# Layer 0's result bias as an 89th row of the second expert product

### What is the reference?

```python
scores = xf @ gate_w.T + gate_b + bias
top_scores, top_idx = jax.lax.top_k(scores, TOP_K)
gates = jax.nn.softmax(top_scores, axis=-1)
comb = jnp.sum(jax.nn.one_hot(top_idx, E, dtype=gates.dtype) * gates[..., None], axis=1)
h = jax.nn.silu(jnp.einsum('td,ehd->teh', xf, w1) + b1)
y = jnp.einsum('teh,edh->ted', h, w2) + b2
out = jnp.einsum('ted,te->td', y, comb)
```

### What does the change do?

For layer 0 the bias matmul of the second product is left out. The first of the two halves of the contraction has the bias as its 89th row instead: a new DMA loads the eight biases in f32 into row 88 of the second weights' first half, and GpSimd fills rows 64 to 127 of the turned inner rows (`hidT`) with ones once, of which VectorE's copies overwrite those up to 87 for each tile. Both halves now contract over 89 rows; in the second half row 88 of the weights is zero. VectorE and TensorE wait for the fill and the load ahead of their loops. Layer 1 stays as it was.

```diff
@@ -48,6 +48,7 @@
 HALF = 256
 ALPHA = 1.702
 LIMIT = 7.0
+HROWS = [HK[0] + 1, HK[1]]
 SLOTS_T = [(T * k - e) // P + e for e, k in zip(EXPERTS, TOPK)]
 WROW = [2 * HB[l] + 2 * D for l in range(2)]
 BROW = [HB[l] + D for l in range(2)]
@@ -346,7 +347,7 @@
         def moe_w2(l, k, e):
             v = big[:, 0:EXPERTS[l] * WROW[l]].rearrange("p (e c) -> p e c", e=EXPERTS[l])
             lo = 2 * HB[l] + k * D
-            return v[0:HK[l], bass.ds(e, 1), lo:lo + D].rearrange("p a b -> p (a b)")
+            return v[0:HROWS[l], bass.ds(e, 1), lo:lo + D].rearrange("p a b -> p (a b)")
 
         def moe_bias(l, lo, hi, e):
             v = brows[0:BIAS_ROWS, 0:EXPERTS[l] * BROW[l]].rearrange("p (e c) -> p e c", e=EXPERTS[l])
@@ -527,6 +528,10 @@
                     nc.sync.dma_start(wqkv[:, :, :], dram["wqkv"][1]).then_inc(ld_wqkv[1], 16)
                     zero_rows(0)
                     keep_biases(0)
+                    sp.wait_ge(ld_w_lo[0], 16)
+                    nc.sync.dma_start(
+                        big[HK[0]:HK[0] + 1, 0:spare].rearrange("p (e c) -> p e c", e=EXPERTS[0])[:, :, 2 * HB[0]:2 * HB[0] + D],
+                        dram["bias0"][:, HB[0]:BROW[0]].unsqueeze(0)).then_inc(ld_bias, 16)
                 else:
 
                     load_biases(1)
@@ -633,6 +638,8 @@
                         pool.wait_ge(rstd_ready[0], B + 1)
                         nc.gpsimd.memset(brows_f[:, 0:EXPERTS[0] * BROW[0] // 2], 0.0).then_inc(brows_zero, 1)
                         pool.wait_ge(brows_zero, 1)
+                        nc.gpsimd.memset(hidT[64:P, :, :, :], 1.0).then_inc(ones_set, 1)
+                        pool.wait_ge(ones_set, 2)
                 def gather(i):
 
                     if i >= 4:
@@ -980,7 +987,7 @@
 
 
                 def split_biases():
-                    dve.wait_ge(ld_bias, 16 * (l + 1))
+                    dve.wait_ge(ld_bias, (16, 48)[l])
                     bf = bfull[0:EXPERTS[l], 0:BROW[l]]
                     bp = [bparts[0:EXPERTS[l], r, 0:BROW[l]] for r in range(3)]
                     link(nc.vector.tensor_copy(bp[0], bf))
@@ -1314,6 +1321,9 @@
                     elif not known or 0 <= off - 1 < n:
                         dve_gate(ii, off - 1)
 
+                if l == 0:
+
+                    dve.wait_ge(ones_set, 2)
                 for s in range(STEADY):
                     dve_step(0, s)
                 with dve.Fori(0, (SLOTS_T[l] - STEADY) // UNROLL) as ii:
@@ -1645,10 +1655,12 @@
                     dst = ps[6 + off % 2][:, 0:D]
                     if i >= 2:
                         pe.wait_ge(y_sb[l], i - 1)
-                    nc.tensor.matmul(dst, ones_b[0:BIAS_ROWS, :], moe_bias(l, HB[l], BROW[l], e), start=True, stop=False)
+                    if l == 1:
+                        nc.tensor.matmul(dst, ones_b[0:BIAS_ROWS, :], moe_bias(1, HB[1], BROW[1], e), start=True, stop=False)
                     pe.wait_ge(hT_sb[l], i + 1)
                     for k in range(2):
-                        last = nc.tensor.matmul(dst, hidT[0:HK[l], off % 2, k, :], moe_w2(l, k, e), start=False, stop=(k == 1))
+                        last = nc.tensor.matmul(dst, hidT[0:HROWS[l], off % 2, k, :], moe_w2(l, k, e), start=(l == 0 and k == 0),
+                                                stop=(k == 1))
                     last.then_inc(y_ps[l], 1)
 
                 def pe_step(ii, off):
@@ -1667,6 +1679,7 @@
                 if l == 0:
                     pe.wait_ge(mod_sb[1], 1)
                     pe.wait_ge(rows_read, 4)
+                    pe.wait_ge(ld_bias, 32)
                 pe.wait_ge(brows_ready, 48 * (l + 1))
                 pe.wait_ge(ld_w_lo[l], 16 * (l + 1))
                 if l == 1:
```

### What does the profiler show before the change?

How to read it: one execution, slowest core, us unless ns; L and a number is a source line. 1 busy time by engine, 2 the same in 40 slices (tenths; PEclk the granted TensorE clock), 3 DMA queues, 4 the chain that set the end, 5 groups by cost and what they waited for, 6 DMA issues and landing times.

```text
span 644.3 us, 9619 instructions
## 1 busy us (share of the span) xinstructions
PE 508.8 (79%) x3124; PEld 331.4 (51%) x3124; DVE 355.6 (55%) x831; ACT 241.6 (37%) x530; POOL 224.3 (35%) x232
## 2 busy tenths in 40 slices
PE   4978879997759990648889899633699999999960
PEld 3444445555549980335455555433466666666640
DVE  3549676634654333395868555484654444444425
ACT  1425446643013330211555565313244444444430
POOL 2213022001044406322303121100367777777650
PEclk9989799989569995577989898955799999999995
DMA  8688053094113323189615812583134444444436
GB/s 291 89 99 106 6 124 44 13 356 191 49 53 122 124 82 90 49 108 153 89 11 81 282 37 100 147 347 114 50 57 77 82 82 74 81 77 80 66 44 200
DMA packets 37456, 69.67 MB, mean 108 GB/s; under 512 B 6916, under 2 KB 30164, under 8 KB 36520
## 3 DMA queue, kind: packets, MB, share of 16 engines
q0 software_dynamic: 14496, 31.08, 26.8%
q1 hardware_dynamic: 22632, 38.00, 19.8%
q10 hardware_dynamic: 288, 0.05, 0.0%
HBM read 38.93 MB, written 14.96 MB: 84 GB/s over the span
## 4 chain that ended last, share of the span: by engine, by line
PE 62%; DVE 13%; DMA 13%; issue 4%; ACT 3%; POOL 3%; SPq 0%; POOLq 0%; DVEq 0%; ACTq 0%
PE bank L1630 15%; PE bank L1651 9%; PE bank L1495 6%; PE bank L1465 5%; PE bank L1445 4%; DVE mx L1045 3%; DMA big<-mT 3%; PE bank L1421 3%; PE bank L1612 3%; DMA token_rows<-ptm 2%; PE bank L1383 2%; DMA big<-parts 2%; PE bank L1639 2%; PE bank L1627 2%; PE bank L1598 2%
## 5 line engine op out<-in xcount | busy, mean ns | idle before, releaser
L1045 DVE TENSOR_REDUCE mx<-bank 128x4 f32<-128x512 f32 (+2 forms) x96 | 97.8, 1041 | 41.0 <-PE bank L1448 40.5
L766 ACT ACTIVATE ptm<-bank 128x512 f32<-128x512 f32 x160 | 92.4, 597 | 63.5 <-PE bank L1468 60.6
L1630 PE MATMUL bank<-big,ptm 128*128 x280 | 109.6, 515 | 0.0
L640 POOL DMA_INDIRECT ptm<-token_rows,token x70 | 69.1, 988 | 94.3 <-DVE token L1250 56.5
L649 POOL DMA_INDIRECT sums<-ptm,token x47 | 74.4, 1583 | 31.0 <-ACT ptm L843 29.4
L431 POOL DMA_DIRECT2D big<-parts x72 | 38.8, 546 | 121.9 <-DVE parts L971 58.3
L1445 PE MATMUL bank<-big 96*128 96x128 bf16 (+3 forms) x256 | 64.3, 317 | 21.2 <-DMA big<-parts 14.4
L1465 PE MATMUL bank<-big 98*128 98x128 bf16 (+3 forms) x256 | 68.0, 310 | 11.8 <-DMA big<-mT 7.2
L1651 PE MATMUL bank<-big,ptm 128*128 (+1 forms) x280 | 71.8, 378 | 0.0
L1630 PEld LDWEIGHTS bank<-big,ptm 128*128 128x128 f32 x280 | 50.9, 196 | 25.6 <-issue 23.2
L1296 DVE TENSOR_SCALAR tok<-bank 128x256 f32<-128x256 f32 x47 | 19.9, 424 | 79.0 <-PE bank L1630 78.9
(11 more groups left out here) (177 smaller groups left out, 801.9 us busy)
## 6 DMA issues: line engine op xcount, KB each, us to landing
big<-parts POOLq DMA_DIRECT2D x72, 128.0 KB, 5.9
big<-in_moe_dram SPq DMA_DIRECT2D x1, 6144.0 KB, 18.4
big<-in_moe_dram POOLq DMA_DIRECT2D x1, 4096.0 KB, 16.5
big<-in_moe_dram SPq DMA_DIRECT2D x1, 3456.0 KB, 12.1
big<-parts SPq DMA_DIRECT2D x24, 128.0 KB, 4.7
results<-ptm SPq DMA_DIRECT2D x23, 128.0 KB, 1.7
sums<-zeros SPq DMA_DIRECT2D x2, 1152.0 KB, 17.5
ptm<-zeros SPq DMA_DIRECT2D x1, 2304.0 KB, 13.8
```

The source lines that it names most:

```text
L640: nc.gpsimd.indirect_dma_start(out=xt[:, i % 4, :], out_offset=None, in_=xs[l][:, :], in_offset=bass.IndirectOffsetOnAxis(ap=token[:, i:i ...
L766: nc.scalar.activation(dst, src, ACT.Exp).then_inc(b_exp[l], 1)
L1045: nc.vector.tensor_reduce(mx[:, g % 2, :].rearrange("p (j i) -> p j i", j=HG)[:, j0:j0 + n, i], a_view(c), AX.X, ALU.max).then_inc(a_max[l ...
L1630: last = nc.tensor.matmul(dst, xtT[:, off % 2, k, :], moe_w1(l, k, e), start=False, stop=(k == KD - 1))
```

### How fast was the old version?

| | |
|---|---|
| median of 3 runs | 639.69 us (639.0 to 643.16) |
| the profiled execution, its own time | 646.13 us |
| its span | 644.3 us, 9619 instructions |
| granted TensorE clock, mean over the span | 0.883 |
| busy share: PE, PEld, DVE, ACT, POOL | 79%, 51%, 55%, 37%, 35% |
| chain that ended last, by engine | PE 62%, DVE 13%, DMA 13%, issue 4%, ACT 3%, POOL 3% |

### Faster or slower?

The kernel now needs 0.56% less time.

The kernel after takes 638.85 us (median of 22 runs, 634.86 to 641.17), the kernel before 642.09 us (22 runs, 637.86 to 645.82). The ratio is 0.9944, 95% interval 0.9927 to 0.9962, so the gain is 3.6 us, between 2.4 and 4.7 us. The profiled execution after took 639.90 us, with a span of 638.1 us, 9574 instructions and a granted clock of 0.882 (before 0.883).

What follows compares the result with a forecast made beforehand. TensorE was taken to set the pace in layer 0's expert loop, about 46 us of the span. Removing 23 bias matmuls at 0.107 us saves 2.5 us, additions lying off the chain, giving 637.2 us, range 634.8 to 640.4.

Steps and rivals of the forecast that it cites:

- The price of a matmul: Layer 0's expert loop, second product: each bias matmul, 275 ns as a record but pipelined, holds TensorE's chain only 0.107 us.
- The sum: Layer 0's expert loop: 23 bias matmuls go, one for each tile, 23 x 0.107 us = 2.5 us.
- The feared loss: Second product's first weight load comes into the open whole: 23 x (0.190 - 0.107) = +1.9 us, 641.6 us; expected to hide.
- the saving of the loop: End of layer 0's expert loop: later stages hang on it, so the 2.5 us should arrive whole at the program's end.

### Why was the prediction right on the loop, and what stayed open?

**The main cause.** In layer 0's expert loop TensorE is the pace, without a gap, and each of the 23 bias matmuls held it for 0.11 us. Leaving them out took the loop from 51.08 us to 48.97 and 48.65 us in two profiles, 2.1 to 2.4 us. With the removal alone, nothing put in its place, the loop was 49.01 us and the whole faster by the same ratio as with the full change (0.9943 and 0.9944). So it is the removal of these matmuls that makes the kernel faster; of the additions no gain could be measured.

**The price of a matmul.** The prediction priced a bias matmul by what it takes in the chain, put at 0.107 us (the profile's lines show 0.11), and not by its record of 275 ns. That step held: without it a steady step of the loop takes 2.01 us for 2.13 us, and with four more such matmuls a tile the loop grew by 10.04 us, 0.109 us each. The Trainium skill, TensorE: Matmul & The Clock Gate, section "Back-to-back issue gap", gives N/2.4 + 2.5 ns for the isolated gap of one matmul at the upper clock, which is 109 ns for 256 columns; the trace agrees with 0.109 us. By the record's length the gain would have been put at 23 x 0.275 = 6.3 us.

**Where the loop gave less than 2.5 us.** The sum was a little too large: it counts 23 bias matmuls, and the last of them gave nothing. The last two second products have no other work of TensorE between them but the bias matmul. With it they took 1.86 us in the chain before (238.58 to 240.44 us), and without it they take 1.86 us after:

```profile
238.58 0.87 PE bank L1651 x4
239.44 0.11 PE bank L1648
239.56 0.88 PE bank L1651 x4
```

```profile
233.22 1.86 PE bank L1662 x8
```

Back to back they would take 2 x 0.86 = 1.72 us. The last product needs VectorE's copy of its turned rows; in the program the wait for it stands ahead of this product and, before, behind the bias matmul, which needs no copy. In the timeline after, the copy ends at 233.68 us and the product's first weight load starts at 233.94 us. The profile puts the idle time ahead of the load down to issue, so that the copy is behind it is read from the program:

```profile
233.26 0.42 DVE L1291 COPY ptm<-bank 88x256 f32<-88x256 f32 x1 [0.67 <-PE bank L1649]
...
233.94 0.73 PEld L1662 LDWEIGHTS bank<-big,ptm 89*128 89x128 f32 x4 [0.25 <-issue]
```

That leaves 22 matmuls of 0.11 us, 2.4 us, and one profile after shows just that, 2.43 us. The other shows 2.11 us, and the difference lies at the head of the loop, where the first steps run at the lower of TensorE's clock levels (granted 0.50 and 0.52 in two stretches) and the step at which the granted clock goes to 1.00 differs from profile to profile. In the chain of one profile after, the inner rows' first turning (L1649) still took 0.43 us; in the other, where the clock was 1.00 from 190.60 us on, it took 0.22 us:

```profile
189.23 1.24 PE bank L1640 x4
190.47 0.43 PE bank L1649 x2
```

```profile
189.46 1.14 PE bank L1640 x4
190.60 0.22 PE bank L1649 x2
```

With the first product ahead of it (1.24 and 1.14 us) that is 0.31 of the 0.32 us between the two profiles' loops. No second product had run by then, so this part is where the clock happened to rise, and not the change.

**The weight load.** The feared loss, that the second product's first weight load would come out into the open without the bias matmul ahead of it, did not come. In the steady steps the load starts 0.11 us before the product, while the records of the last turning still run, and the product follows the turning with no gap in the chain. Its record of 190 ns is no measure of what has to be hidden. Only at the last tile does the late load show, in the 0.14 us above.

**The additions.** The fill took 0.52 us on an idle GpSimd, the load of the bias row 0.63 us of its queue. With them and the 89th row in place and the bias matmuls put back, the kernel took 641.77 us against 642.25 us (ratio 0.9991, interval 0.9969 to 1.0013). An 89th row costs the matmul nothing: 380 ns a record for 378 ns with 88 rows.

**What was measured beyond the loop.** The forecast of 637.2 us lies 1.7 us below the median of 638.85 us, and that it lies so near is partly luck: the before runs of the first sitting, from which it was reckoned, were 2.4 us below those of the larger set (639.69 and 642.09 us), and the gain was put smaller than it was measured, which offset this in part. As a difference the forecast was 2.5 us and the measurement 3.6 us, between 2.4 and 4.7 us, and a second set gave 4.8 us, between 3.0 and 6.6 us. The prediction had the saving of the loop arrive at the end as it is. The loop accounts for 2.1 to 2.4 us, and the 1.5 to 2.4 us beyond it were not foreseen.

They lie behind the loop, as far as the profiles show. In a profile of the kernel before and one of the kernel after that reach the loop at the same time (186.35 and 186.36 us) the spans differ by 4.3 us: 2.4 us in the loop and 1.9 us behind it, 1.67 us of that in layer 1's attention, where no instruction was changed. There TensorE was busy for 1 us less after (126.06 for 127.05 us, at a granted clock of 0.87 in both), while VectorE and ScalarE were busy as long as before within 0.1 us. That a saving grows on its way to the end was tried with larger doses and is out: with half of the first product left out too, a loop 8.9 us shorter made the whole 10.6 us faster (8.9 to 12.3), and with four more bias matmuls a tile a loop 10.0 us longer made it 7.5 us slower (5.2 to 9.8). The stretch behind the loop was 399.1 to 403.9 us over all the profiles, and the shortest were those of the kernels with the longest and with the shortest loop, so it does not follow the loop's length. With the 89th row added and the bias matmuls kept, the whole also came out 1.1 us faster than its loop alone would make it, which is within the noise. So an excess of 1 to 2.5 us came with every edit, and nothing ties it to the bias matmul. The granted clock explains part of the spread of the profiles behind the loop, as the last section shows, but not this difference between before and after. Whether the change itself is worth 1 to 2 us there is not shown, and the cause stays open.

### What carries over to other kernels?

A matmul in a loop where TensorE never waits is worth the room between its start and the next start, not its record: here 0.11 us for a record of 275 ns. A bias can ride as one more contraction row of a product that has rows to spare, here at no cost that could be measured (88 to 89 rows), provided the row of ones is outside what the loop overwrites. Before reading a 1 us difference between two profiles, split them at the ends of the changed loop: in this program the unchanged stretch ahead of it differed by 3 us between two profiles of the same kernel.

### What did the runs show of the hardware?

The granted clock behind the loop falls differently from kernel to kernel, and the length of the stretch goes with it. In the stretch of layer 1's attention it was 0.87 for 157.67 us in the kernel before, and 0.90 for 154.70 us both in the kernel with the 89th row and the bias matmuls kept and in the one with four more bias matmuls a tile, for the same work of TensorE within three records (949, 947 and 950 matmuls). Two pieces of it, at the same distances behind the loop, in the kernel before and then in the one with four more bias matmuls (granted clock third from the end):

```profile
342.43:362.43 20.00, 17.70 (x163) 10.19 (x162) 14.04 (x24) 10.41 (x18) 6.49 (x10) 0.91 0.70 202
382.43:400.43 18.00, 15.91 (x126) 9.28 (x118) 9.13 (x23) 9.52 (x18) 4.22 (x3) 0.91 0.25 105
```

```profile
353.12:373.12 20.00, 17.92 (x190) 10.46 (x188) 14.37 (x23) 11.38 (x21) 6.50 (x10) 1.00 0.78 242
393.12:411.12 18.00, 15.02 (x134) 8.44 (x131) 9.12 (x23) 9.67 (x18) 2.55 (x2) 1.00 0.19 82
```

The clock was 0.91 in both pieces in the two profiles before and the two after, whose whole stretch behind the loop took 402.0 to 403.9 us, and 1.00 in both in the three kernels where it took 399.1 to 400.2 us (the 89th row with the bias matmuls kept, four more bias matmuls, half of the first product). In the kernel that only left the bias matmuls out it was 1.00 in the first piece and 0.91 in the second, at 402.9 us. Before and after do not differ in these pieces, so the clock in them does not account for what the change gained beyond the loop.

The executions of one kernel scatter with the granted clock too. Of 20 executions of the kernel before, the fastest took 638.86 us at a mean granted clock of 0.898 and the slowest 647.17 us at 0.883. The means of that set and of the nine executions of the kernel after beside it were the same, 0.8875 and 0.8874, so this mean does not explain the difference between the kernels either. What decides where the clock falls behind the loop, no run here showed.
